# Gated feed-forward experts in a small language-model layer: the gated product moved to PSUM, the last output stored in halves, shorter filler at the switch

## The chip, the cores and the metric

One core of a Trainium2 chip runs the whole layer. The metric is the device time of one execution in microseconds; the runs shown are compared by their median.

## The reference

Token ids (16 x 128) pick rows of an embedding table with a low-rank addition; then comes a gated linear attention with 4 heads, and then, after a layer norm, a feed-forward part with 8 experts. Only the last is touched. In it each expert has its own 16 positions of every sequence, which makes 256 tokens for an expert.

```python
x = inputs.reshape(B, E, C, D)                  # 16 sequences x 8 experts x 16 positions x 256
gate = jnp.einsum('becd,edf->becf', x, w1)      # 256 -> 704
up = jnp.einsum('becd,edf->becf', x, w3)
h = jax.nn.silu(gate) * up
out = jnp.einsum('becf,efd->becd', h, w2)       # 704 -> 256
```

The layer's output is the residual plus this. Everything is float32. The kernel splits each float32 operand of a matmul into a high part in the chip's fp32r type and the rest as a low part, and forms a product from three matmuls: high by high, low by high, high by low.

## The kernel before, in words

The engines run written-out programs of their own (one block for each of SP, POOL, ACT, DVE and PE), which only semaphores tie together. The attention part takes pairs of sequences (NP = 8 steps, two sequences of 128 tokens each) through a pipeline. At the end of it the last pair is closed by hand: PE runs the output projection, `keep_warm(n)` (L1044, n matmuls of an identity with itself into bank 0, whose result nobody reads), the transposes of the normed rows xn of the last pair into two banks (L1284 to L1290), seven more identity matmuls (L1292), and then waits for `x2lo_done` (L1293). ACT copies the transposed rows to x2_hi (L646), DVE subtracts to x2_lo (L973), and the last of these subtractions lets PE start with the experts. This place is called the switch here.

The expert stage: e runs over 8 experts, c over FC = 6 chunks of the 704 hidden columns (five of 128 and a last of 64). For each chunk

- PE, `up` (L1295): 12 matmuls of 256 columns (6 for the last chunk) give gate and up of the chunk side by side in one of three banks, `gu_ps[c % 3]`, banks 0 to 2;
- ACT: silu of the gate half into s_act (L672), an SBUF tile that lies in am;
- DVE: times the up half into h32 (L1001), which is SBUF, the attention's tile og; the trace calls it og;
- ACT: copy of the product to h_hi (L677, in the helper at L494), fp32r, the tile o_hi;
- DVE: product minus h_hi gives h_lo (L1009), the tile o_lo, for the last chunk the upper half of h_hi;
- PE, `down` (L1310): h_hi and h_lo as weights, two token halves t of 128, w2's chunk as the moving operand, 6 matmuls (4 for the last chunk) into `y_ps[s][t]`, two banks for each parity s of the expert.

PE's order is up(c), then down(c - 2); the last two down blocks of an expert, 4 and 5, come behind the first two up blocks of the next. s_act, h32, h_hi and h_lo have three column places, c % 3. An h place is used again once down(c - 3) is done.

In between, the next expert's weights are split, into the places whose last reader is done. ACT writes the high parts: w1 and w3 (`w13_high`, 512 columns a chunk) behind its silu, w2 (`w2_high`, 256 columns) behind its copy. POOL subtracts for the low part of w1 and w3 (L483), DVE for that of w2 (`w2_low`, L980), which stands in DVE's queue between the product and the subtraction L1009. DVE adds the residual to the finished expert's y (`result`, L983, two additions at L989) behind the subtraction of the next expert's chunk 2. SP refills the raw weights, reads the residual rows from scratch and stores 256 KB for each expert (`store_out`, L358) once y_done tells it. For the last expert, PE runs down blocks 3, 4 and 5 behind its last up block, DVE does both additions and SP issues one store.

Of the kernel before, what the change touches and what calls it, by code (L numbers as in the profile page):

```python
# [17 lines left out]
B, S, D = 16, 128, 256  # L18
# [5 lines left out]
E, F = 8, 704  # L24
P = 128
# [4 lines left out]
FC = -(-F // P)  # L30
# [35 lines left out]
def layer_kernel(nc, ids, table, w_attn, w_o, low_rank, g_norm, w13, w2,  # L66
# [5 lines left out]
    with ctx:  # L72
# [3 lines left out]
        def sem(name):  # L76
            return ctx.enter_context(nc.semaphore(name))
# [60 lines left out]
        h32 = og[:, :, :].rearrange("p a n -> p (a n)")  # L138
# [19 lines left out]
        y_ps = [[bank[3], bank[4]], [bank[5], bank[6]]]  # L158

# [35 lines left out]
        stored = [sem(f"stored{s}") for s in range(2)]  # L195

# [63 lines left out]
        def rows2(c):  # L260
            return P if c < FC - 1 else FT

# [36 lines left out]
        def _(sp):  # L299
# [81 lines left out]
            for e in range(E - 3, E + 1):  # L381
                expert(e, e % 2)
            for s in range(2):
                sp.wait_ge(stored[s], 16 * (E // 2 + 1))
# [107 lines left out]
        def _(act):  # L492
# [172 lines left out]
            def expert(e, s, before=True, after=True):  # L665
                for c in range(FC):
# [4 lines left out]
                    w = c % 3 * ET  # L671
# [5 lines left out]
                    copy(h_hi[0:r, w:w + ET], h32[0:r, w:w + ET]).then_inc(hhi_done, 1)  # L677
# [14 lines left out]
        def _(dve):  # L692
# [300 lines left out]
            def expert(e, s, before=True, after=True):  # L993
                for c in range(FC):
                    n = e * FC + c
                    r = rows2(c)
                    w = c % 3 * ET
# [3 lines left out]
                    nc.vector.tensor_tensor(h32[0:r, w:w + ET], s_act[0:r, w:w + ET], up, ALU.mult).then_inc(mul_done, 1)  # L1001
# [7 lines left out]
                    nc.vector.tensor_tensor(low, h32[0:r, w:w + ET],  # L1009
# [11 lines left out]
            result(E - 1, 1)  # L1021

        @block.tensor
        def _(pe):
# [259 lines left out]
            for t in range(2):  # L1284
                keep_warm(2)
                pe.wait_ge(closing["xn"], t + 1)
                for k in range(KT):
                    last = nc.tensor.transpose(xt2_out(close_xt2[t], k, t),
                                               xn[:, t, k * P:(k + 1) * P], ident[:, :])
                last.then_inc(closing["xt2"], 1)  # L1290

            keep_warm(7)  # L1292
# [17 lines left out]
            def down(e, s, c):  # L1310
# [6 lines left out]
                for t in range(2):  # L1317
                    w = c % 3 * ET + t * P
# [7 lines left out]
                last.then_inc(down_done, 1)  # L1326

            def expert(e, s, before=True):
                for c in range(FC):
                    up(e, c)  # L1330
                    if c >= 2:
                        down(e, s, c - 2)
                    elif before:
                        down(e - 1, 1 - s, FC - 2 + c)
# [3 lines left out]
            down(E - 1, 1, FC - 2)  # L1338
            down(E - 1, 1, FC - 1)
# [49 lines left out]
```

## Time and profile before

| | us |
|---|---|
| median of 3 runs | 270.13 (269.88 to 270.41) |
| profiled execution, its own time | 270.18 |
| its span, first to last instruction | 268.4 |
| PE busy in the span | 256.6 (96%) |
| DVE busy | 211.9 (79%) |
| ACT busy | 175.2 (65%) |
| POOL busy | 112.8 (42%) |
| first and last matmul of the expert stage start at | 169.60 and 264.81 |

The profile is of one execution. A matmul of 256 columns has a row of 0.28 us, but the next one starts some 0.12 us behind it, so the rows overlap and a busy PE can still have short gaps. PEld is the load of the weights, which runs beside the matmul before it. A row in brackets tells how long an engine was idle ahead of an instruction and who released it. Times in the timeline count from the start of the span. A helper writes all fp32r copies of ACT (L494), so these are told apart by their tiles.

### The profile page before, as it was taken

Reading aid. Unit: us, or ns where it says so; the run is one execution under the profiler, and the core shown is the slowest. Engines: PE = TensorE matmul, PEld = TensorE weight load, DVE = VectorE, ACT = ScalarE, POOL = GpSimd, SP = SyncE. Lnnn points to the kernel's source line nnn. Section 1 sums busy time; section 2 is a strip of 40 time slices with the busy share of each in tenths; the row PEclk is TensorE's granted clock in tenths of the full one; section 3 lists DMA queues with packets and bytes.
Section 4 is the critical chain, followed back from the end, with each engine's and each line's share of the span. In section 5 each row is a group of like instructions: output and inputs, shape, how many; then the busy total and the mean of one; then the engine's idle time right before and its main releaser. Section 6 shows DMA issues by size and latency. Waiting matters only on the chain.

```text
span 268.4 us, 6042 instructions
## 1 busy us (share of the span) xinstructions
PE 256.6 (96%) x1996; PEld 238.7 (89%) x1996; DVE 211.9 (79%) x458; ACT 175.2 (65%) x366; POOL 112.8 (42%) x136
## 2 busy tenths in 40 slices
PE   6599999999999999999999999999999999999994
PEld 6486988989989889889899789999999999999993
DVE  4667677887787877877876967589998989999863
ACT  4377565875875785768758551487777677768641
POOL 4423243262462361421603233376565665665500
PEclk9999999999999999999999999999999999999999
DMA  4686742102103012001001002693749394850211
GB/s 126 154 329 206 210 167 43 42 0 42 43 4 61 20 29 54 0 2 39 0 2 39 0 2 63 175 355 119 235 177 319 128 364 124 304 188 11 78 43 39
DMA packets 11530, 29.08 MB, mean 108 GB/s; under 512 B 1392, under 2 KB 6000, under 8 KB 11504
## 3 DMA queue, kind: packets, MB, share of 16 engines
q1 hardware_dynamic: 10736, 26.51, 29.1%
q0 software_dynamic: 768, 2.23, 4.6%
q8 instruction: 16, 0.26, 0.4%
q14 instruction: 10, 0.08, 0.1%
HBM read 24.54 MB, written 4.19 MB: 107 GB/s over the span
## 4 chain that ended last, share of the span: by engine, by line
PE 45%; DVE 3%; ACT 1%; issue 1%; DVEq 0%; POOL 0%; POOLq 0%; ACTq 0%
PE bank L1031 10%; PE bank L1032 10%; PE bank L1033 10%; PE bank L1322 5%; PE bank L1323 4%; PE bank L1325 3%; PE bank L1047 1%; DVE og L775 1%; PE bank L1113 1%; PE bank L1133 1%; PE bank L1084 1%; DVE ss L766 1%; DVE qg L810 0%; PE bank L1072 0%; ACT lsig L541 0%
## 5 line engine op out<-in xcount | busy, mean ns | idle before, releaser
L483 POOL TENSOR_TENSOR e_lo<-raw,e_hi 128x512 fp32r<-128x512 f32 (+1 forms) x42 | 52.9, 1265 | 33.0 <-ACT e_hi L494 32.2
L1031 PE MATMUL bank<-x_hi,e_hi 128*128 128x256 f32 x176 | 49.3, 280 | 0.0
L1032 PE MATMUL bank<-x_lo,e_hi 128*128 128x256 f32 x176 | 49.2, 279 | 0.0
L1033 PE MATMUL bank<-x_hi,e_lo 128*128 128x256 f32 x176 | 49.2, 279 | 0.0
L494 ACT ACTIVATE e_hi<-raw 128x512 fp32r<-128x512 f32 (+2 forms) x96 | 46.9, 494 | 0.1
L494 ACT ACTIVATE o_hi<-og 128x256 fp32r<-128x256 f32 (+1 forms) x48 | 20.1, 418 | 23.3 <-DVE og L1001 23.0
L1009 DVE TENSOR_TENSOR o_lo<-og,o_hi 128x256 fp32r<-128x256 f32 x40 | 29.6, 739 | 5.0 <-ACT o_hi L494 2.9
L1031 PEld LDWEIGHTS bank<-x_hi,e_hi 128*128 128x128 f32 x176 | 33.3, 189 | 0.0
L1033 PEld LDWEIGHTS bank<-x_hi,e_lo 128*128 128x128 f32 x176 | 33.1, 188 | 0.0
L1032 PEld LDWEIGHTS bank<-x_lo,e_hi 128*128 128x128 f32 x176 | 33.0, 188 | 0.0
L980 DVE TENSOR_TENSOR e_lo<-raw,e_hi 128x256 fp32r<-128x256 f32 x42 | 31.2, 743 | 0.0
L1322 PE MATMUL bank<-e_hi,o_hi 128*128 128x256 f32 x96 | 27.2, 288 | 0.4 <-DVE o_hi L1009 0.4
L1031 PE MATMUL bank<-wa_hi,x_hi 128*128 128x512 f32 x64 | 26.6, 416 | 0.0
L1323 PE MATMUL bank<-e_lo,o_hi 128*128 128x256 f32 x96 | 26.3, 278 | 0.0
L1033 PE MATMUL bank<-wa_hi,x_lo 128*128 128x512 f32 x64 | 25.2, 394 | 0.0
L1001 DVE TENSOR_TENSOR og<-am,bank 128x256 f32<-128x256 f32 (+1 forms) x48 | 19.9, 415 | 6.6 <-ACT am L672 6.1
L1032 PE MATMUL bank<-wa_lo,x_hi 128*128 128x512 f32 x64 | 25.1, 392 | 0.0
L410 POOL DMA_INDIRECT Hres<-table,ids_ok x16 | 17.8, 1112 | 13.5 <-DMA raw<-w_attn 6.1
L1325 PE MATMUL bank<-e_hi,o_lo 128*128 128x256 f32 x80 | 22.2, 278 | 0.0
L497 ACT ACT_TABLE_LOAD x16 | 20.5, 1283 | 1.1 <-PEq L1380 0.8
L775 DVE SCALAR_TENSOR_TENSOR og<-bank,rr,sg 128x128 f32<-128x128 f32 x64 | 18.0, 344 | 4.0 <-POOL rr L439 3.3
L672 ACT ACTIVATE am<-bank 128x256 f32<-128x256 f32 (+1 forms) x48 | 17.6, 368 | 4.9 <-PE bank L1033 4.6
(126 smaller groups left out, 682.8 us busy)
## 6 DMA issues: line engine op xcount, KB each, us to landing
raw<-w SPq DMA_DIRECT2D x16, 768.0 KB, 6.1
raw<-w SPq DMA_DIRECT2D x8, 640.0 KB, 5.9
scratch<-Hres SPq DMA_DIRECT2D x16, 128.0 KB
sg<-scratch SPq DMA_DIRECT2D x8, 256.0 KB, 5.0
out<-v_sb SPq DMA_DIRECT2D x8, 256.0 KB, 4.3
raw<-w_attn SPq DMA_DIRECT2D x2, 512.0 KB, 4.9
raw<-w_attn SPq DMA_DIRECT2D x1, 528.0 KB, 3.8
raw<-w_o SPq DMA_DIRECT2D x1, 512.0 KB, 3.7
```

What stands on the lines that cost most here:

```text
L483: nc.gpsimd.tensor_tensor(e_lo[:, a:a + n], raw[1 - s][:, a:a + n], e_hi[:, a:a + n].bitcast(f32), ALU.subtract).then_inc(w13_lo_done, 1)
L494: return nc.scalar.activation(dst, src, ACT.Copy)
L497: act.add_instruction(mybir.InstLoadActFuncSet(name=nc.get_next_instruction_name(), engine=mybir.EngineType.Activation, act_func_set_id=n))
L775: last = nc.vector.scalar_tensor_tensor(og[:, t, cols], o_ps[t][:, cols], rr[:, t, h:h + 1], sg[:, t, cols], ALU.mult, ALU.mult)
L980: nc.vector.tensor_tensor(e_lo[:, a:a + n], raw[1 - s][:, a:a + n], e_hi[:, a:a + n].bitcast(f32), ALU.subtract).then_inc(w2_lo_done, 1)
L1009: nc.vector.tensor_tensor(low, h32[0:r, w:w + ET], h_hi[0:r, w:w + ET].bitcast(f32), ALU.subtract).then_inc(hlo_done, 1)
L1031: mm(out, wh, xh, start=k == 0, stop=False)
L1032: mm(out, wh, xl, start=False, stop=False)
L1033: last = mm(out, wl, xh, start=False, stop=k == n - 1)
L1322: mm(y, h_hi[:, h], e_hi[:, a:a + D], start=c == 0, stop=False)
L1323: last = mm(y, h_hi[:, h], e_lo[:, a:a + D], start=False, stop=c == FC - 1)
L1325: last = mm(y, h_lo[:, h], e_hi[:, a:a + D], start=False, stop=False)
```

## The change

It has three parts.

- The product of silu and up goes to bank 7 of PSUM instead of SBUF, in two places of 256 columns (c % 2), and ACT's copy and DVE's subtraction read it there. Bank 7 is free in this stage. For s_act, h_hi and h_lo the last chunk gets a fourth column place.
- In the last expert the down blocks 2 and 3 both come behind the last up block, and blocks 4 and 5 are done for token half 0 and then for token half 1, each half ended by a semaphore of its own. DVE adds and SP stores each half by itself, 128 KB each.
- At the switch the two identity matmuls ahead of each half's transposes go, and the seven behind them become five.

```diff
--- before.py
+++ after.py
@@ -135,7 +135,6 @@
         rr = sb("rr", [P, 2, H])
 
         s_act = am[:, :, :, :, :].rearrange("p a b c t -> p (a b c t)")
-        h32 = og[:, :, :].rearrange("p a n -> p (a n)")
         h_hi = o_hi[:, :, :, :].rearrange("p a h t -> p (a h t)")
         h_lo = o_lo[:, :, :, :].rearrange("p a h t -> p (a h t)")
         lr_raw = sq[:, :].rearrange("p (a n) -> p a n", a=2)
@@ -156,6 +155,7 @@
         g_ps = [bank[7], bank[6]]
         gu_ps = [bank[0], bank[1], bank[2]]
         y_ps = [[bank[3], bank[4]], [bank[5], bank[6]]]
+        h_ps = bank[7]
 
 
         ids_in, ids_done, consts, lr_in, wa_in, wa_v_in, wa_g_in, wo_in, gn_in = map(
@@ -193,6 +193,7 @@
         res_in = [sem(f"res_in{s}") for s in range(2)]
         y_done = sem("y_done")
         stored = [sem(f"stored{s}") for s in range(2)]
+        half_down, half_y, half_stored = sem("half_down"), sem("half_y"), sem("half_stored")
 
 
 
@@ -259,6 +260,14 @@
 
         def rows2(c):
             return P if c < FC - 1 else FT
+
+        def slot(c):
+
+            return (c % 3 if c < FC - 1 else 3) * ET
+
+        def product(c):
+
+            return h_ps[0:rows2(c), c % 2 * ET:(c % 2 + 1) * ET]
 
 
         def first_chunk(i):
@@ -378,10 +387,14 @@
             with sp.Fori(0, E // 2 - 2) as pair:
                 for s in range(2):
                     expert(pair * 2 + (1 + s), 1 - s)
-            for e in range(E - 3, E + 1):
+            for e in range(E - 3, E):
                 expert(e, e % 2)
-            for s in range(2):
-                sp.wait_ge(stored[s], 16 * (E // 2 + 1))
+            for t in range(2):
+                sp.wait_ge(half_y, t + 1)
+                sp.dma_start(out[E - 1, :, t * D:(t + 1) * D], y_out[:, 1, t * D:(t + 1) * D]).then_inc(half_stored, 16)
+            sp.wait_ge(stored[0], 16 * (E // 2 + 1))
+            sp.wait_ge(stored[1], 16 * (E // 2))
+            sp.wait_ge(half_stored, 2 * 16)
 
         @block.gpsimd
         def _(pool):
@@ -668,13 +681,13 @@
                     r = rows2(c)
                     act.wait_ge(up_done, n + 1)
                     need(act, mul_done, n - 2)
-                    w = c % 3 * ET
+                    w = slot(c)
                     nc.scalar.activation(s_act[0:r, w:w + ET], gu_ps[c % 3][0:r, 0:ET], ACT.Silu).then_inc(act_done, 1)
                     if after:
                         w13_high(e, s, c)
                     act.wait_ge(mul_done, n + 1)
                     need(act, down_done, n - 2)
-                    copy(h_hi[0:r, w:w + ET], h32[0:r, w:w + ET]).then_inc(hhi_done, 1)
+                    copy(h_hi[0:r, w:w + ET], product(c)).then_inc(hhi_done, 1)
                     if c >= 2 and after:
                         w2_high(e, s, c - 2)
                     if c < 2 and before:
@@ -994,11 +1007,11 @@
                 for c in range(FC):
                     n = e * FC + c
                     r = rows2(c)
-                    w = c % 3 * ET
+                    w = slot(c)
                     dve.wait_ge(act_done, n + 1)
                     need(dve, hlo_done, n - 2)
                     up = gu_ps[c % 3][:, ET:2 * ET] if r == P else gu_ps[c % 3][FT:2 * FT, 0:ET]
-                    nc.vector.tensor_tensor(h32[0:r, w:w + ET], s_act[0:r, w:w + ET], up, ALU.mult).then_inc(mul_done, 1)
+                    nc.vector.tensor_tensor(product(c), s_act[0:r, w:w + ET], up, ALU.mult).then_inc(mul_done, 1)
                     if c >= 3 and after:
                         w2_low(e, s, c - 3)
                     if c < 3 and before:
@@ -1006,7 +1019,7 @@
                     dve.wait_ge(hhi_done, n + 1)
 
                     low = h_lo[:, w:w + ET] if r == P else h_hi[FT:2 * FT, w:w + ET]
-                    nc.vector.tensor_tensor(low, h32[0:r, w:w + ET],
+                    nc.vector.tensor_tensor(low, product(c),
                                             h_hi[0:r, w:w + ET].bitcast(f32), ALU.subtract).then_inc(hlo_done, 1)
                     if c == 2 and before:
                         result(e - 1, 1 - s)
@@ -1018,7 +1031,12 @@
                     expert(pair * 2 + s, s)
             expert(E - 2, 0)
             expert(E - 1, 1, after=False)
-            result(E - 1, 1)
+            dve.wait_ge(res_in[1], slot_count(E - 1, 1))
+            dve.wait_ge(stored[1], slot_count(E - 1, 1))
+            for t in range(2):
+                dve.wait_ge(half_down, t + 1)
+                cols = slice(t * D, (t + 1) * D)
+                nc.vector.tensor_tensor(y_out[:, 1, cols], y_ps[1][t][:, 0:D], h_res[:, 1, cols], ALU.add).then_inc(half_y, 1)
 
         @block.tensor
         def _(pe):
@@ -1282,14 +1300,13 @@
             keep_warm(7)
             xt2(M)
             for t in range(2):
-                keep_warm(2)
                 pe.wait_ge(closing["xn"], t + 1)
                 for k in range(KT):
                     last = nc.tensor.transpose(xt2_out(close_xt2[t], k, t),
                                                xn[:, t, k * P:(k + 1) * P], ident[:, :])
                 last.then_inc(closing["xt2"], 1)
 
-            keep_warm(7)
+            keep_warm(5)
             pe.wait_ge(x2lo_done, NP)
 
             def up(e, c):
@@ -1307,15 +1324,15 @@
                                     [(e_hi[:, o:o + P], e_lo[:, o:o + P]) for o in at], xs)
                 last.then_inc(up_done, 1)
 
-            def down(e, s, c):
+            def down(e, s, c, halves=(0, 1)):
                 n = e * FC + c
                 a, _ = chunk2(c)
                 pe.wait_ge(hlo_done, n + 1)
                 pe.wait_ge(w2_lo_done, n + 1)
                 if c == 0:
                     need(pe, y_done, e - 1)
-                for t in range(2):
-                    w = c % 3 * ET + t * P
+                for t in halves:
+                    w = slot(c) + t * P
                     h, y = slice(w, w + P), y_ps[s][t][:, 0:D]
 
 
@@ -1323,20 +1340,25 @@
                     last = mm(y, h_hi[:, h], e_lo[:, a:a + D], start=False, stop=c == FC - 1)
                     if c < FC - 1:
                         last = mm(y, h_lo[:, h], e_hi[:, a:a + D], start=False, stop=False)
-                last.then_inc(down_done, 1)
+                return last
 
             def expert(e, s, before=True):
                 for c in range(FC):
                     up(e, c)
+                    if c == FC - 2 and e == E - 1:
+                        continue
                     if c >= 2:
-                        down(e, s, c - 2)
+                        if c == FC - 1 and e == E - 1:
+                            down(e, s, c - 3).then_inc(down_done, 1)
+                        down(e, s, c - 2).then_inc(down_done, 1)
                     elif before:
-                        down(e - 1, 1 - s, FC - 2 + c)
+                        down(e - 1, 1 - s, FC - 2 + c).then_inc(down_done, 1)
 
             for e in range(E):
                 expert(e, e % 2, before=e > 0)
-            down(E - 1, 1, FC - 2)
-            down(E - 1, 1, FC - 1)
+            for t in range(2):
+                down(E - 1, 1, FC - 2, (t,))
+                down(E - 1, 1, FC - 1, (t,)).then_inc(half_down, 1)
 
 
 def kernel(x, L0_tok_base_weight, L0_tok_lora_A, L0_tok_lora_B, L0_attn_Wq, L0_attn_Wk, L0_attn_Wv,
```

## Rows read from the trace of the kernel before

**Rows 1.** The expert stage in one stretch: busy us and instructions of each engine, granted clock, DMA.

```profile
170.00:264.00 94.00, 93.91 (x795) 92.83 (x793) 82.33 (x152) 67.03 (x180) 52.90 (x42) 1.00 0.54 186
```

**Rows 2.** Timeline, first and last stall of PE in the expert stage (start us, us, engine, line).

```profile
203.46 2.22 POOL L483 TENSOR_TENSOR e_lo<-raw,e_hi 128x512 fp32r<-128x512 f32 x2 [1.47 <-ACT e_hi L494]
...
203.80 1.28 DVE L1009 TENSOR_TENSOR o_lo<-og,o_hi 128x256 fp32r<-128x256 f32 x1 [0.15 <-ACT o_hi L494]
...
204.87 0.28 PE L1033 MATMUL bank<-x_hi,e_lo 128*128 128x256 f32 x1
...
205.14 0.39 PE L1322 MATMUL bank<-e_hi,o_hi 128*128 128x256 f32 x1
...
205.37 0.28 PE L1323 MATMUL bank<-e_lo,o_hi 128*128 128x256 f32 x1
...
252.48 0.28 PE L1033 MATMUL bank<-x_hi,e_lo 128*128 128x256 f32 x1
...
252.91 0.28 PE L1323 MATMUL bank<-e_lo,o_hi 128*128 128x256 f32 x1
```

**Rows 3.** Waits from 170 to 264 us: who waited for what, us in total, times, longest.

```profile
PEld bank L1322 <- DVE o_lo L1009: 0.7, 4, 0.2
```

**Rows 4.** Groups by shape, 169.5 to 265 us: count | busy us, mean ns | idle before.

```profile
L980 DVE TENSOR_TENSOR e_lo<-raw,e_hi 128x256 fp32r<-128x256 f32 x42 | 31.2, 743 | 0.0
L1009 DVE TENSOR_TENSOR o_lo<-og,o_hi 128x256 fp32r<-128x256 f32 x40 | 29.6, 739 | 5.0 <-ACT o_hi L494 2.9
...
L494 ACT ACTIVATE o_hi<-og 128x256 fp32r<-128x256 f32 x40 | 16.7, 418 | 16.3 <-DVE og L1001 16.0
L1001 DVE TENSOR_TENSOR og<-am,bank 128x256 f32<-128x256 f32 x40 | 16.5, 413 | 6.3 <-ACT am L672 6.1
```

**Rows 5.** The instructions of L973 (ns min/median/max).

```profile
L973 DVE TENSOR_TENSOR x_lo<-bank,x_hi x2: 410/417/424, 168.3 to 168.7; 128x256 fp32r<-128x256 f32 x2
```

**Rows 6.** Groups by shape of ACT, 160 to 169.5 us.

```profile
L494 ACT ACTIVATE x_hi<-bank 128x256 fp32r<-128x256 f32 x2 | 0.8, 384 | 0.4 <-PE bank L1288 0.4
```

**Rows 7.** Timeline of the switch, PE and then DVE.

```profile
167.84 0.44 PE L1288 MATMUL bank<-ident,xn 128*128 128x128 f32 x2
168.11 1.73 PE L1047 MATMUL bank<-ident 128*128 128x128 f32 x14
169.60 0.36 PE L1031 MATMUL bank<-x_hi,e_hi 128*128 128x256 f32 x1
...
167.37 0.41 DVE L840 TENSOR_SCALAR xn<-Hres,mv,rstd 128x256 f32<-128x256 f32 x1 [0.72 <-POOL rstd L475]
...
168.30 0.85 DVE L973 TENSOR_TENSOR x_lo<-bank,x_hi 128x256 fp32r<-128x256 f32 x2
```

**Rows 8.** Timeline of the end.

```profile
262.03 0.42 ACT L494 ACTIVATE o_hi<-og 128x256 fp32r<-128x256 f32 x1 [0.49 <-DVE og L1001]
...
262.56 0.38 ACT L672 ACTIVATE am<-bank 64x256 f32<-64x256 f32 x1
...
262.97 0.42 DVE L1001 TENSOR_TENSOR og<-am,bank 64x256 f32<-64x256 f32 x1
...
263.88 0.42 DVE L1009 TENSOR_TENSOR o_hi<-og,o_hi 64x256 fp32r<-64x256 f32 x1 [0.48 <-ACT o_hi L494]
...
264.35 0.38 PE L1322 MATMUL bank<-e_hi,o_hi 128*128 128x256 f32 x1 [0.44 <-DVE o_hi L1009]
...
265.12 0.76 DVE L989 TENSOR_TENSOR v_sb<-bank,sg 128x256 f32<-128x256 f32 x2 [0.83 <-PE bank L1323]
265.90 0.34 SPq L360 DMA_DIRECT2D out<-v_sb  x1
```

**Rows 9.** DMA from 265.9 to 268.4 us in 40 slices, and its one transfer.

```profile
GB/s 0 0 0 0 0 0 0 0 0 0 0 0 0 197 295 328 426 426 393 328 393 426 328 393 197 66 0 0 0 0 0 0 0 0 0 0 0 0 0 0
...
out<-v_sb SPq DMA_DIRECT2D x1, 256.0 KB, 2.0
```

**Rows 10.** Two stretches of 4 us: PE's busy time and the granted clock.

```profile
0.00:4.00 4.00, 1.69 (x8) 1.00 0.42 99
166.00:170.00 4.00, 3.83 (x34) 1.00 0.25 70
```

## The prediction

> **What bounds the kernel now.** I read the stretches first: from 170 to 264 us TensorE (PE) is busy for 93.91 of 94.00 us, with 795 matmuls, at a granted clock of 1.00, while VectorE (DVE) is busy for 82.33, ScalarE (ACT) for 67.03 and GpSimd (POOL) for 52.90 us [rows 1]. That is one matmul each 0.118 us. So the expert stage is bound by the number of matmuls, and this change takes none away there; whatever it gains must be a place where PE waits. The profile's busy figure hides these (a matmul's row is 0.28 us long, so gaps under that don't show), so I went through the start-to-start distances in the timeline. Of the 800 matmuls of the stage, five stand out in the same way: the first of down block 4 of an expert. [Rows 2] has the first in full and the last in its matmuls: PE's last matmul of the next expert's first up block starts at 204.87 and the down block's second at 205.37. Two pitches take 0.50 us where 0.235 is normal: 0.265 us lost, of which the second half is a weight load that is no longer hidden. The waits view names the releaser, o_lo at L1009 [rows 3].
>
> The cause is one row further up: the L1009 subtraction takes 1.28 us, from 203.80 to 205.08, and POOL works on its own subtraction L483 from 203.46 [rows 2]. Over the stage L1009 averages 739 ns and the w2 subtraction L980 743 ns, although neither is larger than L1001 with 413 ns [rows 4]. L1009 and L980 read two operands from SBUF, as does L483; L1001 has one of its two in PSUM and never took over 424 ns. So a DVE subtraction of two SBUF tensors waits for a running POOL instruction.
>
> **Part 1: the product in PSUM.** Per chunk it changes three instructions, 48 times each. L1009 becomes PSUM and SBUF to SBUF. The same form and size stands in the trace at the switch, L973: 410 to 424 ns [rows 5]. I take 0.42 us, with or without POOL. DVE's busy time falls by 40 x (739 - 420) ns = 12.8 us, which is worth nothing by itself. The copy to o_hi now reads PSUM: 384 ns for ACT's copy of that size from a bank [rows 6] against 418 ns [rows 4], 0.03 us less. The product L1001 now writes PSUM; no DVE instruction of the trace does that. Nearest rows: 413 ns for the same inputs into SBUF, and 384 ns for ACT, which writes SBUF too; above, nothing that I see exceeds the 739 ns of the blocked form. I take 0.42 and keep 0.38 to 0.74.
>
> What is late next? In the stalled place L1009 would run from 203.80 to 204.22, and the down block asks for it at 204.99. That is 0.77 us of room, against 0.3 us for the dearest product. L980 stays as it is and stands ahead of L1009 in DVE's queue. Blocked in full it adds some 0.9 us (1.28 - 0.42), which could eat that room; but the 0.87 us that L1009 lost at an expert's chunks 0 and 4 is returned ahead of it, and with no backlog DVE gets to chunk 4 sooner. So I take the stalls as gone. The five, one per expert from 205 to 253 us, lose from 0.265 down to 0.195 us (252.48 to 252.91), 1.2 us in all; four others of 0.02 to 0.09 us make 0.1 after half of them are left in. **Part 1: 1.3 us**, bounds 0 and 1.4. The new buffer has two places, chunk c waits for the subtraction of c-3 as before, and the last chunk's own column slot only relaxes a reuse: 0.
>
> By the Trainium skill, VectorE: DVE Perf Modes, section on the TRN2 errata, an operand in PSUM costs DVE a longer fixed time than SBUF (120 against 58 cycles, an estimate of 65 ns at 0.96 GHz). The trace doesn't agree: L973 with its PSUM operand takes 410 to 424 ns and the last, unblocked L1009 of two SBUF operands stays within that. By that table the two subtractions in the last expert's chain would take 0.13 us more and the result would be 268.1.
>
> **Part 2: the switch.** Three edits remove six identity matmuls of 128 columns, each two passes in the rows: 14 rows for seven from 168.11 to 169.60 make 0.213 us each; by their weight loads' pitch it is 0.22 to 0.23. The two ahead of the second half's transposes lie beside a wait: xn's second half is ready at 167.37 + 0.41 = 167.78, and the transposes start at 167.84 with them [rows 7]. They give 0 to 0.06 us. The same two ahead of the first half free only a transpose whose reader, ACT, is still busy with the pair before: 0. Of the last seven two go, 0.45 us: PE would be free at about 169.15. x2_lo's last half is written at 168.30 + 0.85 = 169.15, and PE needs about 0.05 us to see it, so it starts at 169.20 instead of 169.60. **0.4 us**, bounds 0.35 and 0.45; from here on x2_lo is what is late, and the DVE chain sets the start.
>
> **Part 3: the end.** Before: ACT copies the product of chunk 4 at 262.03, makes silu of chunk 5 at 262.56, which PE's last up block had just released; the chain silu, product, copy, subtraction ends at 264.30; four matmuls from 264.35; two adds of 0.76 us from 265.12; the store issued at 265.90 [rows 8]. Now the up block comes 6 matmuls (0.7 us) earlier, but most of that is lost: ACT still does the copy of chunk 4 first, so silu of chunk 5 starts at about 262.41, and DVE is busy with chunk 4's subtraction until 262.86, where its product started at 262.97. That gives 0.11 us, the shorter copy 0.03, and as much as 0.25 where the instructions overlap: I take 0.2. Behind the chain stood four matmuls and two adds, 1.55 us. Now the first half's last 2, the second half's 5, the flush of 0.28 us and one add make 0.23 + 0.6 + 0.3 + 0.42 = 1.55 us: nothing. The first half's add and store issue lie beside PE's second half. SP gets one more issue, 0.34 us, about 0.55 us ahead of the second, so it isn't in its way. The last store is 128 instead of 256 KB. The latter moves for about 13 of 40 slices of 2.5 us, 0.8 us, and lands 2.0 us after issue [rows 9]; half of it is 0.4 us less, nothing if the fixed part hides it. Rows of 1 KB instead of 2 may be a little slower: 0.35. **Part 3: 0.55 us**, bounds 0.1 and 0.65.
>
> **Sum.** 1.3 + 0.4 + 0.55 = 2.25 us off the profiled execution's 270.18 (its span of 268.4 and 1.8 around it) is 267.93. The median of the runs shown is 270.13, 0.05 away, so I say 267.9. A measurement of this kernel can tell about 0.2%, 0.54 us, from no change.
>
> **The rivals.**
> A. The wait only moves. L980, still with two SBUF operands, is blocked in L1009's place and down block 4 waits all the same. For it: L980 averages 743 ns already. Against it: it would have to cost 0.77 us more than now at just that chunk. Part 1 gives 0.3 at most: 269.0. Chance 0.12.
> B. Product writes into PSUM are dear, or the store's time is all fixed. With 0.74 us for a product, two of them stand in the end's chain (+0.6), the switch still gives 0.4: 1.3 + 0.4 - 0.1 = 1.6, so 268.5. Chance 0.12.
> C. The change does nothing that counts: parts 1 and 3 both fail and only 0.4 is left, 269.7. Chance 0.05.
> D. Slower: the clock. With the identity matmuls gone PE does about 2.5 us of work between 166 and 170 instead of 3.83 [rows 10]. If the granted clock fell to 1.2 GHz there, each matmul of 256 columns would take 0.107 us longer. It decides from 21 matmuls on (2.25 / 0.107), and for 0.54 us beyond it 26 are needed, some 5.8 us at the lower level; with 50 of them it is 273.3. Against it: between 0 and 4 us PE was busy for 1.69 us only, and the row still grants 1.00 [rows 10]. Chance 0.03. The Trainium skill, TensorE: Matmul & The Clock Gate, Part 1, has activity alone release the clock, by which this would be a loss of its own; the trace agrees as far as nothing fell in it.
> E. More than I count: the whole kernel at its best bounds, 1.4 + 0.45 + 0.65 and small waits in the first expert, 267.5 or somewhat below. Chance 0.1.
> The forecast keeps 0.58.
>
> **The numbers.** 267.9 is the likeliest case. The range reaches down to E's bounds with the spread of a median (0.3 us), 267.2, and up to take in B and A, 269.0. Faster by over 0.2% is everything but C and D and a weak A: 0.92. Within 0.2%: 0.05. Slower: 0.03.
>
> **What would show it.** L1009's mean falls to 420 ns with no row over 450, and L1001 and L494 on the product stay under 430; L980 still shows rows over 1 us. The wait of L1322 for o_lo disappears, and no start-to-start distance of two matmuls in the stage is over 0.3 us ahead of the last expert's end. The first expert matmul comes about 0.4 us earlier against the rest, released by x_lo. The last store is issued 0.2 us sooner after the last expert's fifth up block, and the span ends 2.1 instead of 2.5 us behind it. The prediction is wrong if the stage's length, from its first matmul to the last up block, changes by less than 1 us, or if PEclk shows anything but 9.

## The result and the profile after

The changed kernel takes 268.09 us (median of 9 runs, 267.72 to 269.59) where the kernel before takes 270.16 (9 runs, 269.67 to 271.6): a ratio of 0.992, 95% interval 0.9898 to 0.9941, so 2.1 us or 0.8% faster. The profiled execution took 268.16 us with a span of 266.4.

The expert stage in one stretch, against [rows 1]:

```profile
170.00:262.00 92.00, 91.94 (x791) 91.74 (x790) 59.56 (x151) 68.34 (x180) 54.71 (x42) 1.00 0.55 190
```

791 matmuls in 92 us is one each 0.116 us; it was 0.118. DVE fell from 88% to 65% of the stage; PE is as busy as before, which says again that the busy figure doesn't see what was gained. Line numbers have moved: L1014 is the product (L1001 before), L1022 its subtraction (L1009), L993 the w2 subtraction (L980). Groups by shape of DVE, against [rows 4]:

```profile
L993 DVE TENSOR_TENSOR e_lo<-raw,e_hi 128x256 fp32r<-128x256 f32 x42 | 17.6, 419 | 0.2
L1014 DVE TENSOR_TENSOR bank<-am,bank 128x256 f32<-128x256 f32 x40 | 17.2, 430 | 24.9 <-ACT am L685 24.0
L1022 DVE TENSOR_TENSOR o_lo<-bank,o_hi 128x256 fp32r<-128x256 f32 x40 | 17.0, 425 | 5.7 <-ACT o_hi L507 2.2
```

The product's subtraction fell from a mean of 739 to 425 ns, and its instructions hardly differ now (ns min/median/max, before and after):

```profile
L1009 DVE TENSOR_TENSOR o_lo<-og,o_hi x40: 409/425/1299, 172.6 to 262.5; 128x256 fp32r<-128x256 f32 x40
L1022 DVE TENSOR_TENSOR o_lo<-bank,o_hi x40: 424/425/426, 172.5 to 260.8; 128x256 fp32r<-128x256 f32 x40
```

Before, 16 of the 40 start while a POOL subtraction runs, and these take 619 to 1299 ns; the other 24 take at most 426. Now 35 of the 40 start while one runs, and none takes longer for it. The w2 subtraction fell as well, from 743 to 419 ns. Nothing about it was changed. Its rows, before and after:

```profile
L980 DVE TENSOR_TENSOR e_lo<-raw,e_hi x42: 414/502/1546, 177.3 to 257.7; 128x256 fp32r<-128x256 f32 x42
L993 DVE TENSOR_TENSOR e_lo<-raw,e_hi x42: 412/418/426, 176.7 to 256.1; 128x256 fp32r<-128x256 f32 x42
```

Before, 27 of the 42 start while a POOL subtraction runs, and all but one of these are held up; now none starts with more than 0.15 us of one left. The timeline around the place of [rows 2] shows why (2.25 us for POOL is two instructions together):

```profile
202.32 2.25 POOL L496 TENSOR_TENSOR e_lo<-raw,e_hi 128x512 fp32r<-128x512 f32 x2 [0.75 <-ACT e_hi L507]
...
202.63 0.42 DVE L1022 TENSOR_TENSOR o_lo<-bank,o_hi 128x256 fp32r<-128x256 f32 x1
...
203.20 0.43 DVE L1014 TENSOR_TENSOR bank<-am,bank 64x256 f32<-64x256 f32 x1
...
203.55 0.41 DVE L993 TENSOR_TENSOR e_lo<-raw,e_hi 128x256 fp32r<-128x256 f32 x1
...
204.08 0.42 DVE L1022 TENSOR_TENSOR o_hi<-bank,o_hi 64x256 fp32r<-64x256 f32 x1
```

Chunk 4's subtraction (202.63) runs through at 0.42 us while POOL works; before, this one took 1.28 us, and each instruction behind it was late. DVE's product for the last chunk (203.20) now starts as soon as ACT has its silu (203.17), the w2 subtraction 0.35 us behind it, and the last chunk's own subtraction takes 0.42 us again. The waits, against [rows 3]:

```profile
DVE bank L1014 <- ACT am L685: 24.0, 31, 2.2
ACT am L685 <- PE bank L1051: 18.9, 34, 2.2
...
PEld bank L1339 <- DVE o_hi L1022: 0.9, 1, 0.9
```

PE waits for DVE once, in the last expert; DVE waits for ACT's silu and ACT for PE, as it should be where PE sets the pace. Behind the first expert matmul (169.48; the second starts 0.22 us later) no two matmuls start more than 0.13 us apart until 261.66. Before, each of the five stalls was two distances of 0.20 to 0.27 us; they are gone. From the first expert matmul to the last matmul of the last expert's down block 3 it is 91.83 us (261.31), before 93.33 us (169.60 to 262.93, this row):

```profile
262.93 0.28 PE L1325 MATMUL bank<-e_hi,o_lo 128*128 128x256 f32 x1
```

That is **1.50 us**.

The switch, against [rows 7]:

```profile
167.64 0.41 DVE L853 TENSOR_SCALAR xn<-Hres,mv,rstd 128x256 f32<-128x256 f32 x1 [0.72 <-POOL rstd L488]
...
168.11 0.44 PE L1305 MATMUL bank<-ident,xn 128*128 128x128 f32 x2 [0.69 <-DVE xn L853]
...
168.38 1.28 PE L1065 MATMUL bank<-ident 128*128 128x128 f32 x10
168.57 0.85 DVE L986 TENSOR_TENSOR x_lo<-bank,x_hi 128x256 fp32r<-128x256 f32 x2
...
169.48 0.38 PE L1049 MATMUL bank<-x_hi,e_hi 128*128 128x256 f32 x1
```

xn's second half was written at 167.78 before and at 168.05 here: the part ahead was 0.27 us slower in this execution, which the change doesn't touch. (In its first 20 us PE had a mean granted clock of 0.91, where the profile before has 1.00.) From there to the first expert matmul it is 1.43 us instead of 1.82: **0.39 us**. The last x_lo ends at 169.42, the matmul starts at 169.48.

The end, against [rows 8]:

```profile
260.38 0.38 ACT L507 ACTIVATE o_hi<-bank 128x256 fp32r<-128x256 f32 x1 [0.49 <-DVE bank L1014]
...
260.66 0.37 ACT L685 ACTIVATE am<-bank 64x256 f32<-64x256 f32 x1
...
260.80 0.42 DVE L1022 TENSOR_TENSOR o_lo<-bank,o_hi 128x256 fp32r<-128x256 f32 x1 [0.45 <-ACT o_hi L507]
...
261.25 0.43 DVE L1014 TENSOR_TENSOR bank<-am,bank 64x256 f32<-64x256 f32 x1
261.31 0.28 PE L1342 MATMUL bank<-e_hi,o_lo 128*128 128x256 f32 x1
...
261.72 0.38 ACT L507 ACTIVATE o_hi<-bank 64x256 fp32r<-64x256 f32 x1 [0.69 <-DVE bank L1014]
262.13 0.42 DVE L1022 TENSOR_TENSOR o_hi<-bank,o_hi 64x256 fp32r<-64x256 f32 x1 [0.44 <-ACT o_hi L507]
...
262.60 0.39 PE L1339 MATMUL bank<-e_hi,o_hi 128*128 128x256 f32 x1 [0.66 <-DVE o_hi L1022]
...
263.24 0.92 DVE L1039 TENSOR_TENSOR v_sb<-bank,sg 128x256 f32<-128x256 f32 x2 [0.69 <-PE bank L1340]
...
263.69 0.82 SPq L394 DMA_DIRECT2D out<-v_sb  x2
```

Silu of chunk 5 runs beside the copy of chunk 4, but its product at 261.25 stands behind DVE's subtraction of chunk 4. The two issues are one row there; a window that starts behind the first shows the second alone:

```profile
264.18 0.33 SPq L394 DMA_DIRECT2D out<-v_sb  x1
```

From down block 3's last matmul to the last store's issue it is now 2.87 us (261.31 to 264.18), before 2.97 (262.93 to 265.90): 0.10 us. From the issue to the span's end it is 2.19 us (to 266.37) instead of 2.52 (to 268.42): 0.33. Both halves in the DMA view (GB/s in 40 slices of 0.065 us), against [rows 9]:

```profile
GB/s 0 0 0 0 0 0 0 0 0 79 189 378 347 315 362 221 111 126 347 315 378 347 300 189 32 0 0 0 0 0 0 0 0 0 0 0 0 0 0 0
...
out<-v_sb SPq DMA_DIRECT2D x2, 128.0 KB, 1.7
```

A half lands 1.7 us after its issue where the whole took 2.0. Together the end gives **0.43 us**. 1.50 + 0.39 + 0.43 - 0.27 is the 2.05 us by which the spans differ.

### The profile page after: what moved, and what is told of

The parts are those of the page before. It is cut to its first block and busy times, and to the rows that moved or that the text cites. A ratio compares the mean times of both kernels' runs of the same rounds, so it can differ in the third digit from the quotient of the medians.

```text
span 266.4 us, 6021 instructions
## 1 busy us (share of the span) xinstructions
PE 255.4 (96%) x1984; PEld 238.1 (89%) x1984; DVE 189.4 (71%) x458; ACT 176.6 (66%) x366; POOL 114.0 (43%) x136
## 5 line engine op out<-in xcount | busy, mean ns | idle before, releaser
L496 POOL TENSOR_TENSOR e_lo<-raw,e_hi 128x512 fp32r<-128x512 f32 (+1 forms) x42 | 54.7, 1310 | 28.8 <-ACT e_hi L507 28.7
L1014 DVE TENSOR_TENSOR bank<-am,bank 128x256 f32<-128x256 f32 (+1 forms) x48 | 20.6, 430 | 25.9 <-ACT am L685 24.0
L507 ACT ACTIVATE o_hi<-bank 128x256 fp32r<-128x256 f32 (+1 forms) x64 | 28.1, 439 | 13.0 <-PE bank L1131 7.8
L685 ACT ACTIVATE am<-bank 128x256 f32<-128x256 f32 (+1 forms) x48 | 18.3, 381 | 19.7 <-PE bank L1051 18.9
L1339 PE MATMUL bank<-e_hi,o_hi 128*128 128x256 f32 x96 | 26.6, 281 | 0.7 <-DVE o_hi L1022 0.7
L423 POOL DMA_INDIRECT Hres<-table,ids_ok x16 | 17.2, 1074 | 15.0 <-DMA raw<-w_attn 7.6
L1022 DVE TENSOR_TENSOR o_lo<-bank,o_hi 128x256 fp32r<-128x256 f32 x40 | 17.0, 425 | 5.7 <-ACT o_hi L507 2.2
L507 ACT ACTIVATE lr_x<-bank 48x256 fp32r<-48x256 f32 (+2 forms) x17 | 5.4, 354 | 22.6 <-PE bank L1229 20.5
```

The source lines that it names most:

```text
L496: nc.gpsimd.tensor_tensor(e_lo[:, a:a + n], raw[1 - s][:, a:a + n], e_hi[:, a:a + n].bitcast(f32), ALU.subtract).then_inc(w13_lo_done, 1)
L507: return nc.scalar.activation(dst, src, ACT.Copy)
L685: nc.scalar.activation(s_act[0:r, w:w + ET], gu_ps[c % 3][0:r, 0:ET], ACT.Silu).then_inc(act_done, 1)
L1014: nc.vector.tensor_tensor(product(c), s_act[0:r, w:w + ET], up, ALU.mult).then_inc(mul_done, 1)
L1339: mm(y, h_hi[:, h], e_hi[:, a:a + D], start=c == 0, stop=False)
```

## The experiments

Each has its edit, what was expected, and what came out. All ratios are against the kernel before, on the same chip.

**The three parts, each alone on the kernel before.** p_product has the lines of the change for `h_ps`, `slot` and `product`, and nothing else. One of them:

```diff
-        nc.vector.tensor_tensor(h32[0:r, w:w + ET], s_act[0:r, w:w + ET], up, ALU.mult).then_inc(mul_done, 1)
+        nc.vector.tensor_tensor(product(c), s_act[0:r, w:w + ET], up, ALU.mult).then_inc(mul_done, 1)
```

> Part 1 alone on the kernel before: the product goes to bank 7 in two places and the last chunk has its own column place; filler at the switch, order and store of the last expert stay. Theory (a running POOL subtraction holds up a DVE instruction with two SBUF operands, and the backlog of that makes all five stalls): no start-to-start distance of two matmuls over 0.3 us ahead of the last expert's end, L1009's form at 0.42 us throughout, the w2 subtraction too at 0.42 us as in the profile after, 1.3 to 1.5 us faster (ratio 0.995). Rival (the gain after came mostly from the switch and the end): under 0.7 us.

268.62 us against 270.01, ratio 0.9946 (0.9933 to 0.9959): 1.4 us. L1009's form has 424 to 426 ns, L980's 412 to 427 ns, and no stall is left ahead of the end. From the second expert matmul to the end of down block 3 no two matmuls start more than 0.13 us apart. As the theory had it. It is two thirds of the whole gain.

p_switch removes the six identity matmuls:

```diff
-                keep_warm(2)
                 pe.wait_ge(closing["xn"], t + 1)
...
-            keep_warm(7)
+            keep_warm(5)
             pe.wait_ge(x2lo_done, NP)
```

> Part 2 alone on the kernel before: six identity matmuls fewer at the switch. Theory (x_lo sets the start once the filler is shorter): the first expert matmul follows the end of the last x_lo by 0.06 us, 0.4 us faster (ratio 0.9985), the five stalls of 0.2 to 0.27 us stay. Rival (the filler keeps the clock): the granted clock falls somewhere behind the switch and it is slower.

269.65 us, 0.9984 (0.9972 to 0.9996): 0.4 us. The last x_lo ends at 169.84 and the first matmul starts at 169.90; the stalls are where they were.

p_halves has the change without the product in PSUM and with the old filler:

```diff
         def product(c):
...
-            return h_ps[0:rows2(c), c % 2 * ET:(c % 2 + 1) * ET]
+            return h32[0:rows2(c), slot(c):slot(c) + ET]
```

> Part 3 alone on the kernel before (with the last chunk's own column place, product in SBUF): 0.35 to 0.55 us faster, of which 0.25 from the smaller last store (issue of the last store to the span's end 2.26 instead of 2.52 us) and 0.1 to 0.25 ahead of the issue. Rival (the store's time is all fixed): issue to end stays at 2.5 us and it gains 0.1 us.

269.67 us, 0.9984 (0.9975 to 0.9992): 0.3 us. In its trace the last store is issued 96.30 us behind the first expert matmul, exactly as before; issue to span's end is 2.2 us, 0.3 less. So all of it comes from the smaller store and none from the order of the blocks, where I had expected 0.1 to 0.25 us: silu of chunk 5 starts 0.2 us sooner (262.37), but its product only 0.02 us sooner (262.95), as DVE does the subtraction of chunk 4 in between. The three medians add up to 2.1 us, the change's own gain. This run also has the last chunk's own column place, and the five stalls are still there (0.23 to 0.27 us at the first matmul of each), so in p_product it is the product in PSUM that removes them and not that place.

**The order of the last expert's blocks**, changed kernel:

```diff
-                    if c == FC - 2 and e == E - 1:
-                        continue
                     if c >= 2:
-                        if c == FC - 1 and e == E - 1:
-                            down(e, s, c - 3).then_inc(down_done, 1)
                         down(e, s, c - 2).then_inc(down_done, 1)
```

> The changed kernel with the last expert's order of up and down blocks as before (down block 2 ahead of up block 5); the halves stay. Theory (ACT's copy of chunk 4 and DVE's subtraction of it set chunk 5's start, so that the up block's earlier place gives little): 0.1 us slower than the changed kernel, silu of chunk 5 starting 0.02 us behind the last up block. Rival (the order is what the third part gains by): 0.4 us slower.

267.95 us, 0.992 (0.9889 to 0.9952): no slower than the changed kernel. In the traces the last issue stands 94.90 us behind the first expert matmul, with the change's order 94.70. Half of this 0.2 us lies ahead of the end of down block 3 (91.93 against 91.83 us) and half behind it (2.97 against 2.87). So the order may be worth 0.1 us, as the theory had it, which the medians can't show, and not 0.4.

**What holds DVE up.** On the kernel before, POOL keeps writing e_lo but reads next to nothing. This leaves out the low part of w1 and w3.

```diff
-                    nc.gpsimd.tensor_tensor(e_lo[:, a:a + n], raw[1 - s][:, a:a + n],
-                                            e_hi[:, a:a + n].bitcast(f32), ALU.subtract).then_inc(w13_lo_done, 1)
+                    nc.gpsimd.tensor_tensor(e_lo[:, a:a + 2], raw[1 - s][:, a:a + 2],
+                                            e_hi[:, a:a + 2].bitcast(f32), ALU.subtract)
+                    nc.gpsimd.memset(e_lo[:, a + 2:a + n].bitcast(f32), 0.0).then_inc(w13_lo_done, 1)
```

> The kernel before; POOL's subtraction of 512 columns is replaced by one of 2 columns and a memset of the rest of e_lo, so POOL writes as much SBUF but hardly reads any. It leaves out the low part of w1 and w3. Theory (what holds DVE up is that POOL reads SBUF while DVE's second SBUF operand needs the same read path): L1009 and L980 at 0.42 us with hardly a row above 0.5, the five stalls gone. Rival (any running POOL instruction, or its writes, hold DVE up): L1009 and L980 still show rows longer by up to the memset's time.

One run: 268.69 us. POOL's memset (count | busy, mean ns) and DVE's subtraction, still of two SBUF operands (ns min/median/max):

```profile
L485 POOL MEMSET e_lo<- 128x510 f32 x35 | 18.2, 521 | 0.0
```

```profile
L1010 DVE TENSOR_TENSOR o_lo<-og,o_hi x40: 424/425/428, 172.5 to 261.0; 128x256 fp32r<-128x256 f32 x40
```

35 of these 40 subtractions start while a memset runs, with 0.31 to 0.38 us of it left, and not one is over 428 ns. In the kernel before, the one that started with 0.34 us of a POOL subtraction left took 619 ns. The stalls are gone here too. So it is not any running POOL instruction; it is one that reads SBUF, against a DVE instruction with two SBUF operands. The Trainium skill, SBUF — State Buffer, Who interferes with whom, says that a DVE instruction with two SBUF inputs contends with a GpSimd instruction that reads SBUF and not with one that only writes it. By that rule the memsets hold nothing up, and this trace agrees.

The same subtraction in two instructions of half the columns:

```diff
+                    for b in (a, a + n // 2):
+                        last = nc.gpsimd.tensor_tensor(e_lo[:, b:b + n // 2], raw[1 - s][:, b:b + n // 2],
+                                                       e_hi[:, b:b + n // 2].bitcast(f32), ALU.subtract)
+                    last.then_inc(w13_lo_done, 1)
```

> The kernel before; POOL's subtraction is made in two instructions of half the columns. Theory (DVE waits for the end of the running POOL instruction): an L1009 or L980 that meets one is held for at most its 0.65 to 0.75 us, so the longest rows fall from 1.3 and 1.5 to about 1.1 us, and the stalls, which needed 0.3 us more than the slack, go for the greater part: 0.8 to 1.3 us faster. Rival (DVE loses by the total of POOL's work, not by the length of one instruction): means of L1009 and L980 as before, stalls as before, and no gain.

268.58 us, 0.9945 (0.9932 to 0.9958): 1.45 us faster, as much as the product in PSUM, though between 170 and 262 us POOL is busy for 14 us and DVE for 11 us more than there. DVE's subtraction of the product:

```profile
L1011 DVE TENSOR_TENSOR o_lo<-og,o_hi x40: 424/734/795, 172.5 to 260.9; 128x256 fp32r<-128x256 f32 x40
```

The mean of the product's subtraction is 701 ns, nearly the 739 of before, but its longest is 795 instead of 1299 ns, and all stalls are gone. So the mean of this subtraction was not the price; how long the longest was held up counted. The w2 subtraction, in turn, has a mean of 437 ns and a longest of 505 (743 and 1546 before); it starts while a POOL subtraction runs 11 times instead of 27. I had expected longest rows of 1.1 us.

**Does the w2 subtraction need its early place?** Changed kernel, L993 moved behind L1022 in DVE's queue:

> The changed kernel with the w2 subtraction L980 moved behind the subtraction of the product in DVE's queue. Its product subtraction no longer stands behind an instruction that POOL can hold up, but the w2 subtraction now starts when POOL is already running. Theory (the change also cured L980 because DVE, no longer late, starts it ahead of POOL; where it starts later it is held up again, but a place that is held up costs PE nothing while there is slack): L980's form is back at rows of 1.0 us and more, a mean above 700 ns, while no stall over 0.3 us comes back: same as the changed kernel within 0.2 us. Rival (a held-up w2 subtraction stalls PE as the product's did): stalls in every expert, 1 us slower than the changed kernel.

```diff
-                    if c >= 3 and after:
-                        w2_low(e, s, c - 3)
-                    if c < 3 and before:
-                        w2_low(e - 1, 1 - s, FC - 3 + c)
                     dve.wait_ge(hhi_done, n + 1)
...
+                    if c >= 3 and after:
+                        w2_low(e, s, c - 3)
+                    if c < 3 and before:
+                        w2_low(e - 1, 1 - s, FC - 3 + c)
```

268.08 us, 0.9911 (0.9882 to 0.9939), the changed kernel's time. It is held up again,

```profile
L993 DVE TENSOR_TENSOR e_lo<-raw,e_hi x42: 415/710/919, 177.9 to 257.2; 128x256 fp32r<-128x256 f32 x42
```

with a mean of 642 ns (419 in the changed kernel; I had expected over 700 and rows of 1 us), and PE has no stall ahead of the end. The 26 that take over 0.6 us all start while a POOL subtraction runs. So the w2 subtraction is short in the changed kernel because it starts ahead of POOL, and being held up costs nothing while there is slack behind it.

**The filler.** Changed kernel without its last five identity matmuls (the line `keep_warm(5)`):

> The changed kernel without the last five identity matmuls ahead of the experts. Theory (x_lo's last subtraction sets the start): the first expert matmul stays 0.06 us behind the end of x_lo, no change against the changed kernel (268.1). Rival (the filler keeps the clock up): PE idles for about 1.1 us there, the granted clock falls in the next stretch and it is slower by more than 0.5 us.

268.63 us median of 12 runs, 267.51 to 270.12, 0.9949 (0.9928 to 0.997). They are two groups: six of 267.51 to 267.96 us, all with a mean granted clock of 1.000, and six of 269.30 to 270.12, all with 0.994. The profiled one is of the first; there the first matmul follows the last x_lo by 0.06 us as it does with the five, and the windows around the switch show a clock of 1.00. So neither view was right for all runs: nothing is gained at the switch, and half of the runs are slower. Where the clock fell in these, no trace shows.

Then without the three and the seven ahead of them too:

```diff
-            keep_warm(3)
             for t in range(2):
                 output_projection(L, t, close_wo[t]).then_inc(closing["wo"], 1)
-            keep_warm(7)
             xt2(M)
...
-            keep_warm(5)
             pe.wait_ge(x2lo_done, NP)
```

> The changed kernel without any identity matmul from the last output projection on: the three ahead of it, the seven behind it and the last five go. Without the last five alone, half of the runs had a mean granted clock of 1.000 and 267.5 to 268.0 us and half one of 0.994 and 269.3 to 270.1 us. Theory (PE's idle time there lets the granted clock fall for a stretch, and the more so the longer it is): a stretch at the lower level in nearly every run, its place in the profile's windows just behind the switch, 1.5 us or more slower than the changed kernel. Rival (the two groups have another cause): clock at 1.0 and 268 us.

270.56 us median of 10 runs (269.29 to 271.69), ratio 1.0011 (0.9988 to 1.0033), 2.5 us over the changed kernel; all ten have a mean clock of 0.981 to 0.994. The profiled execution is the fastest of them, with 0.994. PE in windows (us busy, granted clock, DMA):

```profile
164.00:166.00 2.00, 0.32 (x3) 1.00 0.00 0
166.00:169.00 3.00, 1.36 (x8) 1.00 0.31 87
169.00:170.00 1.00, 0.96 (x4) 0.57 0.28 49
170.00:171.00 1.00, 1.00 (x7) 0.50 0.76 178
171.00:172.00 1.00, 1.00 (x7) 0.50 0.92 381
172.00:173.00 1.00, 1.00 (x8) 0.73 1.06 429
173.00:174.00 1.00, 1.00 (x11) 1.00 0.99 409
```

PE was busy for 1.7 of the five us up to 169; then the clock is at 0.50, that is 1.2 GHz, for about 3.4 us (by the shares of the windows), and matmuls start 0.21 us apart instead of 0.117 (16 of them from 169.04 on, some 1.5 us lost). What more the other nine runs lose has no trace. So the filler does work, and the change leaves enough of it: the nine runs of the changed kernel have mean clocks of 0.992 to 1.000, and in the profiled one the lower values lie in the opening and behind the last matmul, with 1.00 from 20 to 255 us.

**The end.** Changed kernel, block 4 for both halves first:

```diff
+            down(E - 1, 1, FC - 2)
             for t in range(2):
-                down(E - 1, 1, FC - 2, (t,))
                 down(E - 1, 1, FC - 1, (t,)).then_inc(half_down, 1)
```

> The changed kernel with down block 4 of the last expert done for both halves ahead of block 5's halves. In the profile after PE idles for 0.94 us start to start ahead of block 5, and block 4's second half, three matmuls, comes behind that. Theory (those three fill the idle time): the last store is issued 0.3 to 0.35 us sooner and 267.75 us instead of 268.1, the same against before as the change and 0.13% more. Rival (DVE's two additions of 0.42 us follow each other then, and the second addition waits for the first or for SP): gain under 0.1 us.

267.87 us, 0.9917 (0.9903 to 0.993): 0.2 us below the changed kernel by the medians, with intervals that overlap. The additions follow each other now, and SP's queue is what is late (the last row is its second issue alone):

```profile
263.74 0.76 DVE L1039 TENSOR_TENSOR v_sb<-bank,sg 128x256 f32<-128x256 f32 x2 [0.69 <-PE bank L1340]
264.19 0.82 SPq L394 DMA_DIRECT2D out<-v_sb  x2
...
264.58 0.43 SPq L394 DMA_DIRECT2D out<-v_sb  x1
```

The second addition ends at 264.50. SP's second issue starts at 264.58, 0.39 us behind its first where the changed kernel has 0.49, but it takes 0.43 us instead of 0.33, so that the two together take the same 0.82 us. From the first expert matmul to the end of the second issue it is 95.04 us here and 95.03 in the changed kernel. PE's three matmuls gained nothing. The rival was right.

x_all goes on from there: ACT makes silu of chunk 5 ahead of the copy of chunk 4, DVE the product of chunk 5 ahead of the subtraction of chunk 4, and ACT issues the second store (bank 0 is free by then, so product 5 and the copy of chunk 4 don't meet in a bank). The calls, without their definitions:

```diff
+            last_silu(E - 1, FC - 2)
+            last_silu(E - 1, FC - 1)
+            last_copy(E - 1, FC - 2)
+            last_copy(E - 1, FC - 1)
+            act.wait_ge(half_y, 2)
+            act.dma_start(out[E - 1, :, D:2 * D], y_out[:, 1, D:2 * D]).then_inc(half_stored, 16)
...
+            last_mul(E - 1, FC - 2)
+            last_mul(E - 1, FC - 1)
+            last_low(E - 1, FC - 2)
+            last_low(E - 1, FC - 1)
```

> The changed kernel with a shorter end: in the last expert ACT makes silu of chunk 5 ahead of the copy of chunk 4, DVE its product (into bank 0) ahead of the subtraction of chunk 4, PE does down block 4 for both halves ahead of block 5, and ACT issues the second half's store. Theory (chunk 5 waited for the copy and the subtraction of chunk 4, block 4's second half stood behind the wait, and SP's second issue behind its first): chunk 5's chain ends 0.6 us sooner, the second issue loses 0.15 us more of waiting, 0.6 to 0.8 us faster than the changed kernel, 267.4 us. Rival (PE's own work ahead of block 5 is late then): down blocks 2 to 4 end only 0.35 us before the chain did, so not more than that is gained.

267.29 us (4 runs, 267.25 to 267.65), 0.990 (0.9886 to 0.9915): the fastest of all, 0.8 us below the changed kernel by the medians, though the intervals of the two ratios overlap.

```profile
259.81 0.38 ACT L684 ACTIVATE am<-bank 64x256 f32<-64x256 f32 x1 [0.33 <-PE bank L1092]
...
260.69 0.43 DVE L1040 TENSOR_TENSOR o_lo<-bank,o_hi 128x256 fp32r<-128x256 f32 x1
...
260.91 0.28 PE L1383 MATMUL bank<-e_hi,o_lo 128*128 128x256 f32 x1
...
261.17 0.39 PE L1380 MATMUL bank<-e_hi,o_hi 128*128 128x256 f32 x1
...
262.51 0.76 DVE L1080 TENSOR_TENSOR v_sb<-bank,sg 128x256 f32<-128x256 f32 x2 [0.95 <-PE bank L1381]
262.96 0.34 SPq L393 DMA_DIRECT2D out<-v_sb  x1
263.30 0.38 ACTq L722 DMA_DIRECT2D out<-v_sb  x1
```

Against the first expert matmul (168.95) the last issue stands at 94.35 us, 0.35 sooner than in the changed kernel, and from there to the end it is 2.25 us instead of 2.19. The rest of the difference between the two profiled executions, 0.5 us, lies ahead of the expert stage, where nothing was changed; so 0.3 us is what this edit is shown to give, where I had expected 0.6 to 0.8. The rival named why it isn't more: down blocks 2 and 3 last until 260.91, and block 4 now waits for chunk 4's subtraction, which ends at 261.12.

## Why the prediction came out as it did

**Part 1** was right in its mechanism and a little low: 1.3 us forecast, 1.4 by p_product, 1.50 in the trace. The five stalls went, and the small distances that I had left in by half went too, 1.3 us by the start-to-start distances of [rows 2]'s kind; 0.2 us of the trace's gain is spread over the pitch and has no cause that I can name. The sign that I had named for it, no distance over 0.3 us, was of no use: the longest distance of a stall before is 0.27 us. The product into PSUM takes 430 ns against 413, of which I had allowed 380 to 740. One expectation failed: I had L980 keep rows of over 1 us. All 42 are at 412 to 426 ns. The step that failed is "L980 stays as it is": I had treated the hold-up as a price per instruction, and it fed on itself. One held-up subtraction made the next product late, which put the w2 subtraction behind POOL's start, and that made the next one late. x_w2_behind shows the other half: with the late place and no backlog, it is held up and costs nothing. Rival A, the wait that only moves, had nothing to start from.

The prediction weighed its rows against a table of the Trainium skill, VectorE: DVE Perf Modes, the section on the TRN2 errata, by which a PSUM operand would cost DVE an estimated 65 ns more. The rows decide: the same subtraction takes 425 ns with its PSUM operand (after) and 425 ns with two SBUF operands undisturbed (t_pool_no_read), both as medians.

**Part 2**: 0.4 us forecast, 0.39 in the trace and 0.36 by the median. The start is set by x_lo, 0.06 us ahead, as forecast.

**Part 3** was mis-sized: 0.55 us forecast, 0.43 in the trace, 0.34 alone. Of 0.2 us ahead of the issue 0.10 came, and alone nothing. Chunk 5's chain ended 0.13 us sooner against down block 3, close to the 0.14 us worked out from the rows, and 0.03 us were lost behind it. The step that was too high is the overlap that I added to the 0.14: DVE's subtraction of chunk 4 stands in front of chunk 5's product, and no overlap of ACT helps there. Of 0.35 us for the smaller store 0.33 came. I had let SP's second issue pass as not in the way, which is right for the change, where it starts 0.02 us behind the second addition, but x_block4_first shows that it is next in line.

**The sum** was 2.25 us; 2.32 were found in the trace. That the two agree so well is in part luck, as Part 1 was 0.2 too low and Part 3 0.12 too high. The spans differ by 0.27 less, since the part ahead of the switch was slower in this one execution; without it the profiled 268.16 would be 267.9. The median of 268.09 is 0.2 us from the forecast, within what a measurement can tell.

**Rival D**, the clock, didn't decide here, but it is real, and its place and price were well named: 16 matmuls at the lower level cost 1.5 us, 0.096 us each where I had 0.107. My evidence against it, the quiet first 4 us at a clock of 1.00, was weak: with 0.93 us of idle time in place of the last five fillers, half of the runs show a lower clock, and in the profile after the clock was at 0.71 between 8 and 12 us. By that dip one of the prediction's own signs of being wrong came up, a PEclk other than 9: the page has one 7, in the opening, where nothing was changed. From 20 to 255 us the clock was 1.00, so the sign tells nothing of the change.

## What to carry to other kernels

An engine that is 88% busy and off the critical path can still stall the one that sets the end: look for its longest instruction, not its mean, and for what runs beside it. Here that was a GpSimd subtraction that reads SBUF. Halving the other engine's instruction or moving one operand to PSUM cured it alike. When a hold-up also makes its successors late, removing one removes several, so the trace of before overstates what stays.

Filler matmuls are worth cutting only down to where the first real matmul waits for something else; beyond that nothing was gained here, and with less filler runs came with a lower granted clock. And where a last transfer is split, count the second issue's place in its queue.

## What the runs showed of the hardware that was not expected

- A DVE subtraction of two SBUF operands isn't held up at all by a POOL memset of 0.52 us that runs beside it, though a POOL subtraction of 1.3 us holds one up by as much as 1.1 us (the w2 subtraction: 1546 ns against 418). One that starts first isn't held up: in the changed kernel the w2 subtraction at 202.09 takes 419 ns, though POOL's starts at 202.32.
- Without the last five fillers, six of twelve equal runs of one kernel had a lower mean clock and took 1.8 us longer by the two groups' medians (267.7 and 269.5): a mean over runs hides that, the clock of each run shows it.
- When the second store was ready 0.1 us sooner (x_block4_first), SP's issue of it took 0.43 us instead of 0.33, and it landed 2.20 us behind the start of the first issue, as in the changed kernel.
